# Causal attention inside a nine-stage kernel: one sequence at a time in bfloat16 parts, or three sequences in flight in float32 chunks

## Chip, cores, metric

One Trainium2 chip, one core. The metric is the device time of one execution in microseconds (us). The kernel is a single program of nine stages, which run one behind the other; the change is in the first, a causal attention.

## What is computed

The whole program is four layers; each adds two branches to the residual `x`. The stage that changes is the attention branch of layer 0, on 8 sequences of 512 tokens of width 128, with 16 heads of 8 columns each:

```python
k = (x @ Wk.T).reshape(b, t, h, s)      # x is the layer-normed input, b=8, t=512, h=16, s=8
q = (x @ Wq.T).reshape(b, t, h, s)
v = (x @ Wv.T).reshape(b, t, h, s)
k = _ln(k, kln_w, kln_b)                # a layer norm over the 8 columns of each head
q = _ln(q, qln_w, qln_b)
dot = jnp.einsum('bqhs,bkhs->bhqk', q, k) * scalefactor
dot = jnp.where(causal, -jnp.inf, dot)
attn = jax.nn.softmax(dot, axis=-1)
out = jnp.einsum('bhqk,bkhs->bqhs', attn, v).reshape(b, t, e)
return out @ Wu.T
```

The other stages (local attention, a state-space convolution, three mixtures of experts, a banded attention, a recurrent memory, a 4-bit feed-forward) stay as they are.

## The kernel before

The program names its tiles with a letter for the stage: A is the causal attention, L the local layers behind it, N the banded attention, K the convolution kernels that GpSimd builds. Each engine has its own instruction stream, in the order in which the code stands; engines wait for one another on named counters (`wait_ge`), and nothing reorders them. A stage is a block that ends when all engines have reached its end.

`causal_attention` first loads weights and constants and clears tiles, then opens one block. In it SyncE loads and stores for GpSimd, GpSimd runs `build_kernels` (for a much later stage), and TensorE, ScalarE and VectorE each run a hardware loop `Fori(0, B)` over the 8 sequences `b`. The last wait of a sequence and the first of the next chain them, so that one sequence is done before the next begins. Within a sequence:

- **Preparation.** Four transposes of the input (L360), the projection to k, q and v (L364), then on VectorE and ScalarE the layer norm of the heads (L484 to L513) and the splitting of k and q into three bfloat16 parts that are laid side by side in `kp` and `qp` (48 columns per head, L518 to L527, copies on ScalarE L462).
- **Turns.** 32 matmuls against the identity turn `kp`, 32 turn `qp` (L376), and ScalarE and VectorE copy them to `kT` and `qT` (L466, L531, L532).
- **Scores.** For each head `h`, four matmuls over the 48 rows give the scores of 128, 256, 384 and 512 keys (L393), each followed by one that adds the triangle mask (L394). VectorE takes the row maxima (L541). Two heads are in PSUM at a time.
- **Maxima.** The maxima are split into three parts, put into `qp` as three more columns, and `qp` is turned again (L544 to L550, L376).
- **Transposed scores and product.** For each head `st(h)` computes the scores with keys on partitions, the maximum already taken off (L410, L411), ScalarE the exponential (L472, three calls per head), and `av(h)` the product with V and a column of ones, a tile of 128 rows by 32 columns (L422).
- **End.** The 16 pieces are turned back (L434), divided by their sums (L557, L559), turned (L438), projected (L442) and added to `X` (L562).

After causal_attention, `network` runs `local_layers`, whose first instructions cannot start before the block has ended.

Of the kernel before, what the change touches and what calls it, by code (L numbers as in the profile page):

```python
# [6 lines left out]
P, B, T, D = 128, 8, 4, 128  # L7
# [277 lines left out]
AH, AD, PADH = 16, 8, 64  # L285
VPAD = 32
PARTS = 6 * AD

K_PARTS = {"h": (0, 3, 5), "m": (1, 4), "l": (2,)}
Q_PARTS = {"h": (0, 1, 2), "m": (3, 4), "l": (5,)}

def causal_attention(nc, X, XF, c, w, K):


    with ExitStack() as ctx:
# [3 lines left out]
        wcat = sb("wcat", [P, 384]); wu = sb("wu", [P, D]); hw = sb("hw", [P, 2, 2, AD])  # L301
        sd = sb("sd", [P, 4, 32]); nt = sb("nt", [P, 4, 32])
        tri = sb("tri", [P, 2, P], BF16); identb = sb("identb", [P, P], BF16)
        xb = sb("xb", [P, 4, D]); xT = sb("xT", [P, 512])
        s1 = sb("s1", [P, 4, 32]); cen = sb("cen", [P, 4, 32, AD]); sq = sb("sq", [P, 4, 32, AD]); vr = sb("vr", [P, 4, 32])
        kp = sb("kp", [P, 4, AH, PADH], BF16); qp = sb("qp", [P, 4, AH, PADH], BF16); nm = sb("nm", [P, 4, AH])
        kT = sb("kT", [P, 8, 512], BF16); qT = sb("qT", [P, 8, 512], BF16)
        Vp = sb("Vp", [P, 4, AH, VPAD]); OT = sb("OT", [P, 4, 512]); PT = sb("PT", [P, 2, 1536])
        rd = sb("rd", [P, 4, AH]); on = sb("on", [P, 4, AH, AD]); oT = sb("oT", [P, 512])
        psA = ps("psA", [P, 3072]); psB = ps("psB", [P, 1024])  # L310
        ident = c["ident"]
        S = {n: sem(n) for n in """loaded ones xb_ready x_turned xT_ready qkv_ready v_ready h_sum h_mean h_cen h_sq h_var h_eps h_dev h_newton h_rstd
          h_norm h_gain h_bias part_h rest_m part_m part_l repeated k_turned kT_ready q_turned qT_ready s_ready mx_done
          nm_h nm_m nm_parts q2_turned qT2_ready st_ready exp_done
          av_done o_kept ot_turned rd_ready on_ready o_turned oT_ready y_ready y_added""".split()}
        start_at_one(nc, S, "exp_done y_added mx_done x_turned av_done qkv_ready")
        with nc.Block() as block:
            @block.sync
            def _(sp):
                L = S["loaded"]  # L320
                for k, n in enumerate(("Wk", "Wq", "Wv")):
                    sp.dma_start(wcat[:, 128 * k:128 * k + 128], w[n + "T"]).then_inc(L, 16)
                sp.dma_start(wu[:], w["WuT"]).then_inc(L, 16)
                for k, n in enumerate(("kln", "qln")):
                    sp.dma_start(hw[:, k, 0, :], rows(w[n + "_w"])).then_inc(L, 16)
                    sp.dma_start(hw[:, k, 1, :], rows(w[n + "_b"])).then_inc(L, 16)
                sp.dma_start(tri[:], w["c_tri"]).then_inc(L, 16)
                sp.dma_start(identb[:], w["c_identb"]).then_inc(L, 16)
                sp.wait_ge(L, 160)
            @block.vector  # L330
            def _(v):
                nc.vector.memset(kp[:], 0.0)
                nc.vector.memset(qp[:], 0.0).then_inc(S["ones"], 1)
                nc.vector.memset(Vp[:], 0.0).then_inc(S["ones"], 1)
                v.wait_ge(S["ones"], 2)
                nc.vector.memset(Vp[:, :, :, AD:AD + 1], 1.0)
                nc.vector.memset(kp[:, :, :, PARTS:PARTS + 3], 1.0)
                v.wait_ge(S["loaded"], 160)
                nc.vector.tensor_scalar(hw[:, 1], hw[:, 1], float(AD) ** -0.5, None, ALU.mult)


        def lay(n):
            return {4: (0, 512), 3: (512, 384), 1: (896, 128), 2: (1024, 256)}[n]

        with nc.Block() as block:
# [9 lines left out]
            def _(pe):  # L355
                with pe.Fori(0, B) as b:
                    pe.wait_ge(S["xb_ready"], b + 1)
                    pe.wait_ge(S["exp_done"], b * 48 + 1)
                    for j in range(4):
                        m = nc.tensor.transpose(psA[:, j * P:(j + 1) * P], xb[:, j, :], ident[:])  # L360
                    m.then_inc(S["x_turned"], 1)
                    pe.wait_ge(S["xT_ready"], b + 1)
                    for j in range(4):
                        m = nc.tensor.matmul(psA[:, 512 * (j + 1):512 * (j + 1) + 384], xT[:, j * P:(j + 1) * P], wcat[:], start=True, stop=True)  # L364
                    m.then_inc(S["qkv_ready"], 1)
                    pe.wait_ge(S["v_ready"], b + 1)
                    pe.wait_ge(S["y_added"], b + 1)
                    pe.wait_ge(S["part_l"], 2 * b + 2)
                    pe.wait_ge(S["repeated"], b + 1)

                    def turn(src, half, turned):

                        for g in range(4 * half, 4 * half + 4):
                            tgt = psA[:, g * 512:g * 512 + 512] if g < 6 else psB[:, (g - 6) * 512:(g - 5) * 512]
                            for j in range(4):
# [191 lines left out]
def attention_consts():  # L567
    a = np.arange(128)
# [2016 lines left out]
```

## Time and profile before

| | |
|---|---|
| time, median of 3 runs | 8197.84 us (8193.8 to 8207.55) |
| profiled execution, own time | 8198.14 us |
| its span | 8196.3 us |
| TensorE matmul busy | 6489.1 us, 79% |
| VectorE busy | 4962.8 us, 61% |
| ScalarE busy | 2659.9 us, 32% |
| GpSimd busy | 2737.7 us, 33% |

The profile is of one execution. Busy shares are means over nine stages with different limits. The causal attention is the first sixth of the span: its block begins at about 50 us and its last instruction ends at 1323.75 us. TensorE's clock has two levels, 1.2 and 2.4 GHz; the profile gives the granted clock of a stretch as a share of the higher one.

### The profile page before, as it was taken

How to read it: one execution, taken by the hardware profiler on the slowest of the kernel's cores; microseconds unless marked ns; L12 is line 12 of the kernel's file. 1: busy time of each engine (PE TensorE's matmuls, PEld its weight loads, DVE VectorE, ACT ScalarE, POOL GpSimd, SP SyncE). 2: the span in 40 equal slices, each digit the busy share in tenths (PEclk: the TensorE clock that was granted, in tenths of full speed). 3: DMA queues.
4: the chain of work that ended last, by engine and by line, in shares of the span. 5: the costliest groups of instructions: out<-in, count | busy, mean ns of one | idle time of the engine just before them, and what ended most of it. 6: DMA issues, size and time to landing. Idle time of an engine off the chain costs nothing. (4 is left out here: it accounts for less than half of the span.)

```text
span 8196.3 us, 165027 instructions
## 1 busy us (share of the span) xinstructions
PE 6489.1 (79%) x67387; PEld 3658.0 (45%) x67387; DVE 4962.8 (61%) x7815; ACT 2659.9 (32%) x3814; POOL 2737.7 (33%) x1501
## 2 busy tenths in 40 slices
PE   4878877997997997997997996969996789835533
PEld 1333333554554554554554554845554544413422
DVE  5343343995995995995995993024345444454566
ACT  1222222553553553553553551024442221111111
POOL 6400002773773773773773770000000022200000
PEclk7767867999999999999998996569997799855555
DMA  0000000000000000000000002200000000000000
GB/s 13 2 0 0 0 0 23 10 8 22 10 8 21 10 9 21 10 9 21 10 9 21 10 9 77 102 25 0 0 0 4 20 0 0 0 7 0 3 0 10
DMA packets 164618, 103.56 MB, mean 13 GB/s; under 512 B 120547, under 2 KB 142834, under 8 KB 162866
## 3 DMA queue, kind: packets, MB, share of 16 engines
q1 hardware_dynamic: 164050, 94.96, 4.0%
q8 instruction: 482, 7.90, 0.4%
q14 instruction: 86, 0.70, 0.0%
HBM read 66.82 MB, written 2.42 MB: 8 GB/s over the span
## 5 line engine op out<-in xcount | busy, mean ns | idle before, releaser
L1026 POOL TENSOR_TENSOR Lrn<-Lss,Lmhalf 128x16 f32<-128x16 f32 x384 | 1119.2, 2915 | 539.4 <-DVE Lss L942 539.4
L782 PE MATMUL LpsT<-Luw,LxsT 128*32 128x512 f32 x6144 | 836.4, 606 | 58.7 <-issue 34.9
L1032 POOL TENSOR_TENSOR Lra<-Lra,Lrn 128x1024 f32<-128x1024 f32 x384 | 730.6, 1903 | 45.5 <-POOL Lrn L1026 30.4
L873 ACT ACTIVATE LU<-LpsT 128x512 f32<-128x512 f32 x768 | 456.4, 594 | 562.6 <-PE LpsT L782 562.5
L938 DVE TENSOR_REDUCE Lss<-Lsq 128x16 f32<-128x1024 f32 x384 | 466.2, 1214 | 158.8 <-ACT Lsq L869 155.3
L960 DVE TENSOR_TENSOR Lra<-Lra,Lrb 128x1024 f32<-128x1024 f32 x384 | 468.2, 1219 | 6.5
L1044 POOL TENSOR_TENSOR Lpr<-Lpr,Lrden 128x1024 f32<-128x1024 f32 x192 | 365.1, 1902 | 287.6 <-DVE Lrden L1004 287.6
L770 PE MATMUL LpsK<-Lwqk,LxsT 128*128 128x512 f32 x768 | 396.7, 641 | 48.9 <-ACT LkT L890 38.4
L815 PE MATMUL LpsO<-LU,LPT 128*32 128x128 f32 x12288 | 403.0, 275 | 30.7 <-DVE LPT L982 27.1
L803 PE MATMUL LpsU<-LkT,LqT 64*32 64x64 f32 x24576 | 426.3, 219 | 0.0
L1372 DVE SCALAR_TENSOR_TENSOR Ehg<-EpsUG,Egb,Eus 102x512 f32<-102x512 f32 x256 | 192.1, 750 | 385.6 <-ACT Eus L1307 358.7
L815 PEld LDWEIGHTS LpsO<-LU,LPT 128*32 128x32 f32 x12288 | 355.5, 111 | 156.8 <-issue 121.8
L1790 POOL TENSOR_TENSOR Cus<-Cus,Cgl 128x512 f32<-128x512 f32 x128 | 162.1, 1266 | 773.3 <-DVE Cus L1855 773.3
L770 PE MATMUL LpsQ<-Lwqk,LxsT 128*128 128x512 f32 x768 | 390.4, 632 | 36.1 <-ACT LqT L878 15.5
L803 PEld LDWEIGHTS LpsU<-LkT,LqT 64*32 64x32 f32 x24576 | 384.8, 109 | 63.0 <-issue 46.5
L643 POOL MEMSET Lmhalf<- 128x32 f32 x1 | 0.1, 124 | 1000.5 <-POOLq L24 1000.5
L554 DVE COPY AOT<-ApsB 128x512 f32<-128x512 f32 x32 | 22.1, 691 | 502.5 <-PE ApsB L422 502.5
L422 PE MATMUL ApsB<-APT,AVp 128*32 128x512 f32 (+3 forms) x1024 | 308.8, 453 | 0.0
L869 ACT ACTIVATE Lsq<-LpsK 128x1024 f32<-128x1024 f32 x192 | 196.7, 1024 | 304.0 <-PE LpsK L770 304.0
L770 PEld LDWEIGHTS LpsK<-Lwqk,LxsT 128*128 128x128 f32 x768 | 137.4, 198 | 327.9 <-ACT LkT L890 207.8
L472 ACT ACTIVATE APT<-ApsA 128x512 f32<-128x512 f32 (+1 forms) x384 | 174.3, 527 | 332.3 <-PE ApsA L411 332.3
L541 DVE TENSOR_REDUCE Anm<-ApsA 128x1 f32<-128x128 f32 (+3 forms) x512 | 215.4, 483 | 106.0 <-PE ApsA L394 106.0
(542 smaller groups left out, 13446.7 us busy)
## 6 DMA issues: line engine op xcount, KB each, us to landing
Rtoep<-Kernels SPq DMA_DIRECT2D x8, 4096.0 KB, 12.9
Lwqk<-L_ffn_Wqkv SPq DMA_DIRECT2D x7, 1024.0 KB, 5.0
Lxs<-XF SPq DMA_DIRECT2D x50, 128.0 KB
Lxs<-XF SPq DMA_DIRECT2D x50, 127.0 KB
LxsA<-LXA SPq DMA_DIRECT2D x48, 128.0 KB
LxsA<-LXA SPq DMA_DIRECT2D x48, 127.0 KB
LPT<-L_ffn_Wqkv SPq DMA_DIRECT2D x7, 512.0 KB, 5.8
Lpr<-L_ffn_Wo SPq DMA_DIRECT2D x7, 512.0 KB, 6.4
```

What stands on the lines that cost most here:

```text
L422: m = nc.tensor.matmul(psB[r:r + 32, (g % 2) * 512 + kj * P:(g % 2) * 512 + 512], Vp[:, kj, h, :], PT[:, h % 2, o:o + n], start=(kj == 0), ...
L541: m = nc.vector.tensor_reduce(nm[:, qi, h:h + 1], psA[:, o:o + n], AX.X, ALU.max, negate=True)
L770: m = nc.tensor.matmul(psX[:, n * 512:(n + 1) * 512], xsT[:, par, j, :], wqk[:, c0:c0 + 512], start=True, stop=True)
L782: m = nc.tensor.matmul(psT[32 * q:32 * q + 32, :], xsT[:, par, j, 32 * n:32 * n + 32], uw[:, q, :, :], start=True, stop=True, tile_positio ...
L803: m = nc.tensor.matmul(psU[32 * q:32 * q + 32, o:o + 64], qT[r:r + 64, hp, 32 * wd:32 * wd + 32], kT[r:r + 64, hp, 32 * wd:32 * wd + 64], ...
L815: m = nc.tensor.matmul(psO[32 * wd:32 * wd + 32, 0:D], PT[:, j % 2, o:o + 32], U[:, t, u, g * D:(g + 1) * D], start=(g == 0 and half == 1) ...
L873: nc.scalar.activation(U[:, j, n, :], psT[:], ACT.Copy).then_inc(S["u_copied"], 1)
L938: nc.vector.tensor_reduce(ss[:, 16 * s:16 * s + 16], sq[:, s * 1024:(s + 1) * 1024].rearrange("p (h d) -> p h d", d=LD), AX.X, ALU.add).th ...
L960: nc.vector.tensor_tensor(ra[:, s], ra[:, s], rb[:, s], ALU.add).then_inc(S[add], 1)
L1026: nc.gpsimd.tensor_tensor(rn[:, 16 * s:16 * s + 16], ss[:, 16 * s:16 * s + 16], mhalf[:, 16 * s:16 * s + 16], ALU.pow).then_inc(S["rn_read ...
L1032: nc.gpsimd.tensor_tensor(A, A, bcast(rn[:, 16 * s:16 * s + 16], 2, LD), ALU.mult).then_inc(S[nrm], 1)
L1044: nc.gpsimd.tensor_tensor(pr[:, j % 2], pr[:, j % 2], bcast(rden[:], 2, 64), ALU.mult).then_inc(S["p_ready"], 1)
```

## The change

`causal_attention` is written anew. What it computes stays.

- The hardware loops are gone; Python writes out eleven iterations `it` from -1 to 9 (`range(-1, B + 2)`), each of 12 steps `t`. In one iteration four sequences are at work: `new` is projected and normalised, `now` gets its scores and maxima, `old` its transposed scores, exponentials and product with V, `out` its division and output projection.
- q and k stay in float32. The projection yields them with the head's columns on partitions. The centring of the layer norm is folded into the weights (`wc`), the variance is a matmul with `mean`, the reciprocal deviation is spread back over the columns by matmuls (`spread`). `heads` writes four masked copies of q and k, `qm` and `km`: in copy `j`, each group of 32 partitions keeps head `j` of its four. So a score matmul works on 32 rows, and heads of different groups sit in different row groups of the array.
- Scores come in chunks, 24 for a sequence: two heads (`u`) at a time, in the one tile `psS` (two banks). By kind a chunk holds four blocks of 128 keys with the mask, then 384 and 128 keys, then 256. Transposed scores come in 12 chunks of the same kinds, four heads (`g`) at a time, in the one tile `psP` (four banks). Both tiles are single: a chunk waits until the one before has been taken (`s_taken`, `exp_done`).
- Everything else that needs PSUM goes through one bank `psM`, in a fixed order (`order`), counted by `m_full` and `m_free`.
- The negative maxima go into `nmp` and are turned by four transposes per `j`; VectorE adds them into `qm` (`add_max`), on a row where `km` holds a one.

```diff
-                with pe.Fori(0, B) as b:
...
+                def scores(b, n):
+                    j, a, kind = n // 6, n // 3 % 2, n % 3
+                    if 24 * b + n > 0:
+                        pe.wait_ge(S["s_taken"], 24 * b + n)
...
+                    if kind == 0:
+                        for u in range(2):
+                            nc.tensor.matmul(psS[:, u, :].rearrange("p (q k) -> p q k", q=4), identb[:], bcast(tri[:, 0, :], 1, 4), start=True, stop=True)
+                    for qi, k0, o, m in blocks(kind):
+                        for u in range(2):
+                            r = slice(64 * a + 32 * u, 64 * a + 32 * u + 32)
+                            last = nc.tensor.matmul(psS[:, u, o:o + m], qm[r, b % 3, j, qi * P:(qi + 1) * P], km[r, b % 3, j, k0 * P:k0 * P + m],
+                                                    start=(kind > 0), stop=True, skip_group_check=True, tile_position=(64 * a + 32 * u, 0))
+                    last.then_inc(S["s_ready"], 1)
...
+                def turned_scores(b, n):
+                    j, kind = n // 3, n % 3
+                    if 12 * b + n > 0:
+                        pe.wait_ge(S["exp_done"], 12 * b + n)
...
+                    for kj, q0, o, m in turned_blocks(kind):
+                        for g in range(4):
+                            r = slice(32 * g, 32 * g + 32)
+                            last = nc.tensor.matmul(psP[:, g, o:o + m], km[r, b % 3, j, kj * P:(kj + 1) * P], qm[r, b % 3, j, q0:q0 + m],
+                                                    start=(kind > 0), stop=True, skip_group_check=True, tile_position=(32 * g, 0))
+                    last.then_inc(S["st_ready"], 1)
...
+                for it in range(-1, B + 2):
+                    new, now, old, out = it + 1, it, it - 1, it - 2
+                    for t in range(12):
+                        if has(old) and t == 0:
+                            turn_max(old, 0)
+                        if has(now):
+                            scores(now, 2 * t)
+                        if has(old) and t in (2, 5, 8):
+                            turn_max(old, (t + 1) // 3)
+                        if has(old):
+                            turned_scores(old, t)
+                        if has(old) and t > 0 and t % 3 == 2:
+                            mix(old, t - 1)
+                        if has(now):
+                            scores(now, 2 * t + 1)
+                        if has(old) and t > 0 and t % 3 < 2:
+                            mix(old, t - 1)
+                        if has(new):
...
+                def exponential(b, n):
+                    act.wait_ge(S["st_ready"], 12 * b + n + 1)
...
+                    nc.scalar.activation(PT[:, n % 2, :, 0:cols], psP[:, :, 0:cols], ACT.Exp).then_inc(S["exp_done"], 1)
...
+                def maxima(b, n):
...
+                    if kind == 0:
+                        m = nc.vector.tensor_reduce(nA[:, j, g, :], psS[:].rearrange("p u (q k) -> p u q k", q=4), AX.X, ALU.max, negate=True)
+                    if kind == 1:
+                        nc.vector.tensor_reduce(nO[:, j, g, 2], psS[:, :, 0:384], AX.X, ALU.max, negate=True)
+                        m = nc.vector.tensor_reduce(nO[:, j, g, 0], psS[:, :, 384:512], AX.X, ALU.max, negate=True)
+                    if kind == 2:
+                        m = nc.vector.tensor_reduce(nO[:, j, g, 1], psS[:, :, 0:256], AX.X, ALU.max, negate=True)
+                    m.then_inc(S["s_taken"], 1)
...
+                def newton(b):
+                    v.wait_ge(S["sd_ready"], b + 1)
+                    nc.vector.reciprocal(sf, sf).then_inc(S["newton"], 1)
...
+                    for t in range(12):
+                        if has(old) and t == 0:
+                            add_max(old, 0)
+                        if has(now):
+                            maxima(now, 2 * t)
+                        if has(old) and t in (2, 5, 8):
+                            add_max(old, (t + 1) // 3)
+                        if has(now):
+                            maxima(now, 2 * t + 1)
+                        if has(new) and t == 4:
+                            inverse(new)
+                        if has(new):
+                            if t == 5:
+                                newton(new)
+                            if t == 6:
+                                normalise(new, 0)
...
+                        if has(out):
+                            if t in (5, 8, 9, 10):
+                                divide(out, (5, 8, 9, 10).index(t))
```

On TensorE before, in the middle of a sequence, one head's transposed scores (AkT against AqT, then the mask Atri, into the score tile ApsA) stand ahead of the product of the head before (the exponentials APT with AVp, into ApsB):

```order
L410 MATMUL ApsA<-AqT,AkT 128x512 [waits Aexp_done]
L411 MATMUL ApsA<-Atri,Aidentb 128x128
L410 MATMUL ApsA<-AqT,AkT 128x384
L411 MATMUL ApsA<-Atri,Aidentb 128x128
L410 MATMUL ApsA<-AqT,AkT 128x256
L411 MATMUL ApsA<-Atri,Aidentb 128x128
L410 MATMUL ApsA<-AqT,AkT 128x128
L411 MATMUL ApsA<-Atri,Aidentb 128x128
L417 REGISTER_ALU
L422 MATMUL ApsB<-APT,AVp 32x512 [waits Aexp_done]
```

On TensorE of the change, the second step of an iteration with `now` and `old` at work (ApsS holds scores, ApsP transposed scores, ApsO the product, ApsM everything else):

```order
L446 MATMUL ApsS<-Akm,Aqm 128x256 [waits As_taken]
L446 MATMUL ApsS<-Akm,Aqm 128x256
L464 MATMUL ApsP<-Aqm,Akm 128x384 [waits Aexp_done]
L464 MATMUL ApsP<-Aqm,Akm 128x384 x3
L464 MATMUL ApsP<-Aqm,Akm 128x128 x4
L442 MATMUL ApsS<-Atri,Aidentb 128x512 [waits As_taken]
L442 MATMUL ApsS<-Atri,Aidentb 128x512
L446 MATMUL ApsS<-Akm,Aqm 128x128 x8
L477 MATMUL ApsO<-APT,AV 32x128 [waits Am_free,Aexp_done]
L477 MATMUL ApsO<-APT,AV 32x128 x15
L380 MATMUL ApsM<-AxT,Awc 128x512 [waits Am_free]
```

So scores of one sequence, transposed scores and product of the one before, and a projection of the one behind now alternate on TensorE, where whole phases of one sequence stood behind each other.

On VectorE of the change, around the layer norm's reciprocal deviation (Asd, Ant, Arx) of sequence `new`, in step 4 to 6 of an iteration:

```order
L613 TENSOR_REDUCE AnA<-ApsS 128x8 [waits As_ready]
L639 TENSOR_SCALAR Avr<-ApsM 128x128 [waits Am_free,Am_full]
L615 TENSOR_REDUCE AnO<-ApsS 128x2 [waits As_ready]
L616 TENSOR_REDUCE AnO<-ApsS 128x2
L618 TENSOR_REDUCE AnO<-ApsS 128x2 [waits As_ready]
L644 RECIPROCAL Asd<-Asd 128x128 [waits Asd_ready]
L646 TENSOR_TENSOR Ant<-Asd 128x128 [waits Anewton]
L648 TENSOR_TENSOR Ant<-Ant,Avr 128x128 [waits Anewton]
L650 TENSOR_SCALAR Ant<-Ant 128x128 [waits Anewton]
L652 TENSOR_TENSOR Arx<-Asd,Ant 128x1024 [waits Anewton]
L613 TENSOR_REDUCE AnA<-ApsS 128x8 [waits As_ready]
```

Here the preparation, which stood alone ahead of the scores, has moved between the maxima of another sequence, and the next maximum (the last row) stands behind five instructions and a wait for ScalarE (`sd_ready`).

## Rows read from the trace of the kernel before

**Rows 1.** The page: span, and busy time of each engine.

```profile
span 8196.3 us, 165027 instructions
PE 6489.1 (79%) x67387; PEld 3658.0 (45%) x67387; DVE 4962.8 (61%) x7815; ACT 2659.9 (32%) x3814; POOL 2737.7 (33%) x1501
```

**Rows 2.** Timeline (start, length, engine, line): stage's first and last instruction, two sequence starts.

```profile
50.32 1.28 ACT L449 ACT_TABLE_LOAD   x1 [50.32 <-PEq L317]
...
404.18 1.11 PE L360 MATMUL ApsA<-ident,Axb 128*128 128x128 f32 x4 [0.25 <-ACT Axb L449]
...
558.23 1.11 PE L360 MATMUL ApsA<-ident,Axb 128*128 128x128 f32 x4
...
1323.06 0.69 DVE L562 TENSOR_TENSOR X<-ApsB,X 128x512 f32 x1 [3.62 <-PE ApsB L442]
```

**Rows 3.** Busy time by stretch of sequence 2, PE to POOL, then granted clock.

```profile
404.18:426.65 22.47, 5.53 (x13) 2.98 (x14) 14.93 (x25) 6.36 (x10) 0.00 (x0) 0.58 0.00 0
437.99:476.00 38.01, 38.01 (x127) 13.14 (x127) 25.25 (x60) 0.00 (x0) 0.00 (x0) 0.50 0.00 0
486.20:547.00 60.80, 60.80 (x241) 23.81 (x241) 2.07 (x3) 20.46 (x46) 0.00 (x0) 0.93 0.00 0
```

**Rows 4.** Timeline, TensorE passes: product with V at both clock levels, transposes.

```profile
180.75 3.98 PE L422 MATMUL ApsB<-APT,AVp 128*32 128x512 f32 x8
186.26 2.34 PE L422 MATMUL ApsB<-APT,AVp 128*32 128x512 f32 x8
397.48 1.97 PE L434 MATMUL ApsA<-ident,AOT 128*128 128x128 f32 x16 [0.78 <-DVE AOT L554]
```

**Rows 5.** Timeline, banded attention: mask and four-row-group scores, matmuls and weight loads.

```profile
6243.23 0.81 PE L1478 MATMUL NpsS<-Nband,Nidentb 128*128 128x384 bf16 x4
6243.97 2.00 PE L1482 MATMUL NpsS<-NkT,Nqb 32*128 32x48 f32 x64
6243.97 1.88 PEld L1482 LDWEIGHTS NpsS<-NkT,Nqb 32*128 32x128 f32 x64 [0.32 <-issue]
```

**Rows 6.** Groups by line and shape, VectorE, 370 to 1325 us (busy, mean ns).

```profile
L541 DVE TENSOR_REDUCE Anm<-ApsA 128x1 f32<-128x512 f32 x96 | 65.2, 679 | 0.0
L541 DVE TENSOR_REDUCE Anm<-ApsA 128x1 f32<-128x256 f32 x96 | 39.8, 414 | 0.0
L484 DVE TENSOR_REDUCE As<-ApsA 128x128 f32<-128x1024 f32 x6 | 7.3, 1224 | 22.2 <-PE ApsA L364 22.2
L505 DVE TENSOR_TENSOR Acen<-Acen,Asd 128x1024 f32<-128x1024 f32 x6 | 7.3, 1225 | 0.2
L495 DVE RECIPROCAL Asd<-Asd 128x128 f32<-128x128 f32 x6 | 5.7, 952 | 3.8 <-ACT Asd L455 3.8
L559 DVE TENSOR_TENSOR Aon<-ApsA,Ard 128x512 f32<-128x512 f32 x7 | 4.8, 691 | 0.2
L499 DVE TENSOR_TENSOR Ant<-Ant,Avr 128x128 f32<-128x128 f32 x6 | 1.8, 292 | 0.2
```

**Rows 7.** The same groups for ScalarE.

```profile
L472 ACT ACTIVATE APT<-ApsA 128x512 f32<-128x512 f32 x206 | 111.8, 594 | 267.1 <-PE ApsA L411 267.1
L466 ACT ACTIVATE AqT<-ApsA 128x2048 bf16<-128x2048 f32 x12 | 22.5, 1877 | 296.6 <-PE ApsA L376 296.6
L455 ACT ACT_TABLE_LOAD x6 | 7.7, 1283 | 0.1
L451 ACT ACTIVATE Asq<-Acen 128x1024 f32<-128x1024 f32 x6 | 6.3, 1056 | 50.7 <-DVE Acen L488 50.7
```

**Rows 8.** Timeline, hand-offs between TensorE and VectorE at a sequence's end.

```profile
399.48 0.56 DVE L557 RECIPROCAL Ard<-ApsA 128x64 f32<-128x64 f32 x1 [2.06 <-PE ApsA L434]
400.07 0.69 DVE L559 TENSOR_TENSOR Aon<-ApsA,Ard 128x512 f32<-128x512 f32 x1
400.82 0.66 PE L438 MATMUL ApsB<-ident,Aon 128*128 128x128 f32 x4 [1.38 <-DVE Aon L559]
```

**Rows 9.** GpSimd's build (groups, timeline end); VectorE in 50 to 212 us.

```profile
L124 POOL TENSOR_TENSOR Ktmp<-Kpw 128x4096 f32 x5 | 53.9, 10783 | 4.7 <-DMA KDm<-L_attn_Dm 3.0 <-POOL Kpw L131 1.7
324.05 0.19 POOL L162 TENSOR_TENSOR Kkpad<-Kkpad,KDm 128x1 f32<-128x1 f32 x1
L509 DVE TENSOR_TENSOR Acen<-Acen,Ahw 128x512 f32<-128x512 f32 x2 | 15.8, 7952 | 0.0
```

**Rows 10.** Busy time by stretch, granted clock: banded attention and local layers.

```profile
6287.00:6325.00 38.00, 32.64 (x739) 24.31 (x727) 22.14 (x13) 12.59 (x20) 0.00 (x0) 0.91 0.01 3
1395.00:1500.00 105.00, 98.89 (x1754) 52.03 (x1756) 99.20 (x110) 56.01 (x73) 79.86 (x35) 1.00 0.04 10
```

More of the change, by code:

```diff
@@ new lines, in turn_out, with project_out @@
+                def turn_out(b):
+                    misc("ot", b)
+                    for qi in range(4):
+                        m = nc.tensor.transpose(psM[:, qi * P:(qi + 1) * P], on[:, qi, :], ident[:])
+                    m.then_inc(S["m_full"], 1)
+                def project_out(b):
+                    misc("y", b)
+                    for j in range(4):
+                        m = nc.tensor.matmul(psM[:, j * P:(j + 1) * P], oT[:, j * P:(j + 1) * P], wu[:], start=True, stop=True)
+                    m.then_inc(S["m_full"], 1)
@@ new lines, in keep_out @@
+                def keep_out(b):
+                    full("ot", b)
+                    nc.scalar.activation(oT[:], psM[:], ACT.Copy).then_inc(S["m_free"], 1)
+                keep_weights()
+                for it in range(-1, B + 2):
+                    new, now, old, out = it + 1, it, it - 1, it - 2
+                    for t in range(12):
+                        if has(old):
+                            exponential(old, t)
+                            if t > 0 and t % 3 == 0:
+                                keep_o(old, t // 3 - 1)
+                        if has(new):
+                            if t == 0:
+                                keep_x(new)
+                            if t == 1:
+                                keep_qk(new, 0)
+                            if t == 2:
+                                keep_qk(new, 1)
+                            if t == 3:
+                                keep_v(new)
+                            if t == 5:
+                                deviation(new)
+                            if t == 7:
+                                heads(new, 0, "qm_ready")
+                            if t == 8:
+                                heads(new, 1, "km_ready")
+                        if has(out) and t == 10:
+                            keep_out(out)
+                    if has(old):
+                        keep_o(old, 3)
@@ new lines, in add @@
+                def add(b):
+                    full("y", b)
+                    nc.vector.tensor_tensor(xv[:, b], psM[:].rearrange("p (j c) -> p j c", j=4), xv[:, b], ALU.add).then_inc(S["m_free"], 1)
+                for it in range(-1, B + 2):
+                    new, now, old, out = it + 1, it, it - 1, it - 2
+                    for t in range(12):
+                        if has(old) and t == 0:
[8 more added lines that the diff above has]
+                            inverse(new)
+                        if has(new):
+                            if t == 5:
+                                newton(new)
+                            if t == 6:
+                                normalise(new, 0)
+                            if t == 7:
+                                normalise(new, 1)
+                        if has(out):
+                            if t in (5, 8, 9, 10):
+                                divide(out, (5, 8, 9, 10).index(t))
+                            if t == 11:
+                                add(out)
+                    if has(now):
+                        join_maxima(now)
@@ L2556 @@
     s = stages["L0_attn"]
[L2557 removed]
+    s.update({n + "T": t(s[n].T) for n in ("Wv", "Wu")}, **{n + "N": s[n] for n in ("Wk", "Wq")}, **attention_consts(), **identb)
     x = s.pop("x")
```

433 lines of the change are left out of this document (214 added, 219 removed).

## Prediction

> **What bounds the kernel now.** I read the page first: no engine is busy throughout [rows 1], so the stage has to be read by itself. The timeline gives its bounds: ScalarE's first instruction starts at 50.32, the last addition ends at 1323.06 + 0.69 = 1323.75 us [rows 2]. That is 1273.4 us for 8 sequences, 159 each; sequence 2 takes 558.23 - 404.18 = 154.05. Nothing of the next stage starts earlier, so what the stage loses or gains goes one to one into the total. The stretches of sequence 2 [rows 3] say what ends last where. In the first 22.5 us TensorE works 5.5 us and waits for the layer norm and the splitting on VectorE and ScalarE. In the 38 us of scores TensorE is busy without a gap, at a granted clock of 0.50, the lower level. In the 60.8 us of transposed scores and products it is busy without a gap again, at 0.93. The remaining 33 us are turns, copies and the end. So one sequence is a chain of phases; in two of them TensorE is the limit, in the others one engine waits for another.
>
> **What the change removes.** The chain itself. All 8 x 154 to 159 us go, and the price of the new order stands in their place. I build it from one period of three steps (one `j`: six score chunks, three turned chunks, three products), at the higher clock level.
>
> Prices. A float32 matmul is two passes: the four products of one head stand as 8 instructions and last 2.34 us, of which the last pass takes 0.27 [rows 4]; the other 2432 columns give 0.85 ns each. 16 transposes in 1.97 us give (1.97 - 0.27) / 15 = 0.113 per pass of 128 columns, its 128-column weight load included [rows 4]. Four row groups at once do occur, in the banded attention: 64 passes of 48 columns in 2.00 us, 16 rounds of four, so (2.00 - 0.27) / 15.5 = 0.112 per round, hardly more than one pass [rows 5]. I take a round of 128 columns, in two or four row groups, as 0.113, 256 as 0.22, 384 as 0.33. The bfloat16 mask pass of 512 columns is 0.21 (four of 384 in 0.81 with the run-out [rows 5]). Where the kind of weights changes I add 0.1. Chunks of scores by kind: S0 = 0.2 + 2 x 0.21 + 4 x 2 x 0.113 = 1.5; S1 = 0.1 + 2 x 0.33 + 2 x 0.113 = 1.0; S2 = 0.1 + 2 x 0.22 = 0.55. Turned: T0 = 0.2 + 4 x 0.21 + 0.9 = 2.0, T1 = 1.0, T2 = 0.55. Products: M0 = M1 = 0.92, M2 = 0.48. Maxima on VectorE [rows 6]: R0 (1024 elements) 1.22; R2 (512) 0.68; R1 = 768 elements, between the two rows, 0.95, and 256, 0.41, less an overlap of 0.08: 1.28. Exponentials on ScalarE, by the copies of like size [rows 7]: 1.88 for 2048 elements, 1.06 for 1024. From the last column of a chunk to the engine that takes it 0.2 (run-out 0.16, hand-off 0.03), back to TensorE 0.06 [rows 8].
>
> The period. `psS` is single, so S, maxima, S, maxima alternate; TensorE does T and M meanwhile. Step 0: S0 to 1.5, T0 to 3.5 (R0 1.7 to 2.92 is hidden behind it), S1 to 4.5, M2 to 4.98, wait for R1 (4.7 to 5.98). Step 1: S2 6.04 to 6.6, T1 to 7.6 (the exponential of T0 ended at 5.58), S0 to 9.1, M0 to 10.02, wait for R0 (9.3 to 10.52). Step 2: S1 10.58 to 11.58, T2 to 12.13, M1 to 13.05, S2 13.12 to 13.68, R2 to 14.56. So 14.62 us, TensorE at work for 12.0 of them, and 58.5 us for four periods. ScalarE, with 4.8 us of exponentials in a period and about 3.5 of other things, is never last.
>
> Additions per iteration, where they do not fit into the waits of 1.06, 0.56 and 0.94 us. Three turns of maxima between S and T: 1.5, and 0.9 more where the first waits until ScalarE has copied q out of `psM`. The q projection +0.4, the variance (16 passes, bound by their weight loads) +1.3, the spreads +0.65. VectorE's five instructions of `newton`, 0.95 + 0.29 + 0.29 + 0.23 + 1.22 with hand-offs 3.8 [rows 6], and the division behind it hold up the next R0, queued behind them on VectorE, and for it S1 on TensorE: +2.4. `turn_out` waits for a division that waits for R0: +1.4. At an iteration's end the projection, `add`, `join_maxima` and the first turn of maxima stand in a row: +2.2. Sum 10.75: 69.3 us. For dips of the clock I add 2: 71.
>
> The rest. Preparation now hides behind other sequences, except the first (it = -1), which has no cover: projections 6.0, transposes 1.7, v 2.8, variance 3.5, root with its table load 1.6 [rows 7], newton 3.0, spreads 5.8, masked copies 2.5, weights 2.5, hand-offs 1.6, all at the lower clock: 31. GpSimd's build runs until 324 us, and VectorE's SBUF-to-SBUF operations are drawn out by it: L509 took 7.95 us in that time and 0.69 takes a like one later [rows 6, 9]. That is 14 for it = -1 (45 in all) and 10 for the next three. it = 0 has scores alone; the nearest row is the score stretch at 0.50 [rows 3], so S0 + S1 + S2 = 2.8 + 1.8 + 0.96, maxima 3.2, hand-offs 0.8: 9.6, times 8, with newton 82. it = 8 has T and exponentials alone, 4 x (3.55 + 4.8 + 0.8) and the turns of maxima: 42. it = 9: 11. The block before grows by about 1.2 us (one longer memset, four more loads).
>
> Sum: 51.5 + 45 + 82 + 7 x 71 + 10 + 42 + 11 = 738.5 for the stage's end, 585 earlier than 1323.75. The profiled execution took 8198.14, within 0.3 us of the median of the runs: 8198 - 585 = **7613 us**.
>
> **The rivals.**
>
> *Weight loads that are not hidden in row groups.* The score passes of before pay theirs: in the stretch of scores TensorE's 38 us hold more than the passes' columns [rows 3]; the float32 products and the row groups of rows 4 and 5 don't. With 0.107 more per pass S0 = 2.4, S1 = 1.4, S2 = 0.75, T0 = 2.9, T1 = 1.4, T2 = 0.75, and the same chain gives 19.1 us: 86 per iteration, 7740 us in all. The Trainium skill (TensorE: Matmul & The Clock Gate, section "The mechanism") states this rule: a weight load overlaps running matmuls only when the row group differs. The trace does not bear it out for float32: 64 passes with 64 loads in 2.00 us leave 0.112 for a load and a pass that follow each other in one group. Chance 0.14. The same page (section "Measured speedup vs the span model") measured 3.07 times for four row groups, not four; by that the turned chunks would add an estimated 20 us, some 7633.
>
> *The lower clock throughout.* Nearest against it are the stretches that the stage will resemble: float32 products 0.93 [rows 3], banded row groups 0.91, local layers 1.00 [rows 10]. For it: the scores of before stayed at 0.50 while TensorE had no gap, and score chunks use 64 rows of 128, not many more than the 48 there. Then S 2.8, 1.8, 0.96, T 3.6, 1.8, 1.0, M 1.8, 1.8, 0.95; TensorE has 22 us of work in a period and 6 of other things, no wait is left, and an iteration takes 117: 7 x 46 + 15 more, 7950. Chance 0.09.
>
> *Slower than before: the code itself.* The loops are written out, so each instruction is fetched anew. An iteration holds about 800 passes and 800 weight loads; the stage reaches its old length only if an iteration takes (1323.75 - 51.5 - 45 - 82 - 10 - 42 - 11) / 7 = 155 us, 97 ns per instruction, and is slower from there (at 165 us, 8270). Against it: the banded attention is written out too, and 128 instructions went by in 2.00 us, 16 ns each [rows 5]. Chance 0.03.
>
> *Less waiting than I count*, the additions nearly all hidden: 58.5 + 4 per iteration, 7550 or below. Chance 0.08.
>
> **How the numbers follow.** Forecast, 7560 to 7690: 0.62. Load rival 0.14, clock rival 0.09, hidden additions 0.08, code rival 0.03; 0.04 for stalls that I have not thought of, mostly between 7700 and 8150, 0.01 of it at no change. The range reaches from 7535 to the load rival and mixtures of it with a clock that dips often, 7840, and leaves out the clock rival, the code and half of the unknown. A run tells 0.2% (16 us) from no change. Faster 0.96, within 0.2% 0.01, slower 0.03.
>
> **What would show it.** The next stage's first instructions near 740 us. Steady iterations of 66 to 76 us; a period of three steps near 15, with VectorE's maxima waiting for TensorE at S0 and TensorE for maxima at S1 and S2. A granted clock above 0.9 from the second iteration on and 0.5 in it = 0. Turned chunks T0 in 2 us; if they take 2.9, the load rival holds. The longest wait of VectorE near `sd_ready`. The prediction is wrong if an iteration takes over 80 us, if the masks cost as much as the scores, or if ScalarE ends last.

## The result, and the profile after

The changed kernel took 7587.49 us (median of 4 runs, 7582.08 to 7590.94) beside 8195.82 for the kernel before: a ratio of 0.9255, 95% interval 0.9239 to 0.9271. The prediction was 7613. The profiled execution took 7582.08, 616.1 less than that of before. On the page, TensorE's and VectorE's busy time both fell, and the number of instructions rose [rows 1]:

```profile
span 7580.3 us, 168274 instructions
PE 6063.5 (80%) x69591; PEld 3578.7 (47%) x69599; DVE 4780.1 (63%) x7415; ACT 2629.6 (35%) x3566; POOL 2735.4 (36%) x1501
```

The stage now ends with the addition that starts at 710.74, at 711.43 instead of 1323.75 [rows 2]. That is 612.3 us of the 616.1. An iteration can be bounded by VectorE's last instruction of it (`join_maxima`, L627). Busy time by these stretches (length, then PE, PEld, DVE, ACT, POOL, granted clock, DMA), from it = -1 to it = 9, with it = 2, 5, 6 and 7 left out:

```profile
51.20:83.90 32.70, 16.25 (x53) 11.51 (x54) 8.20 (x8) 12.42 (x18) 28.79 (x7) 1.00 0.02 5
83.90:173.80 89.90, 63.01 (x288) 38.24 (x288) 37.84 (x42) 10.82 (x16) 81.50 (x51) 0.65 0.00 0
173.80:244.60 70.80, 64.91 (x768) 41.73 (x768) 33.72 (x47) 33.07 (x33) 49.99 (x126) 0.94 0.01 2
...
315.40:385.70 70.30, 66.56 (x796) 42.88 (x796) 35.52 (x56) 33.39 (x34) 8.58 (x5) 0.98 0.02 6
385.70:454.80 69.10, 64.98 (x796) 42.30 (x796) 35.56 (x55) 33.61 (x35) 0.00 (x0) 1.00 0.01 2
...
658.10:700.40 42.30, 33.81 (x508) 20.68 (x508) 5.64 (x14) 21.52 (x18) 0.00 (x0) 0.96 0.01 2
700.40:711.40 11.00, 6.25 (x28) 4.47 (x28) 2.87 (x10) 1.11 (x2) 0.00 (x0) 0.69 0.00 0
```

A steady iteration takes 69.1 us when the clock stays up, and TensorE is busy for 64.98 of them: TensorE's work is the bound, VectorE and ScalarE are half idle. (The clock of 1.00 in the first row has no record behind it: the two passes of a projection take 2.05 us there and 1.13 in the steady state.) TensorE's timeline in that iteration, with four of its seven waits (in brackets, with what they are for) and one S0, T0, S1 and M2:

```profile
385.83 0.63 PE L408 MATMUL ApsM<-ident,Anmp 128*128 128x128 f32 x4 [0.54 <-DVE Anmp L627]
...
392.30 0.48 PE L446 MATMUL ApsS<-Akm,Aqm 32*128 32x256 f32 x2 [0.81 <-DVE AnO L616]
392.33 0.59 PE L464 MATMUL ApsP<-Aqm,Akm 32*128 32x384 f32 x2
392.62 0.38 PE L446 MATMUL ApsS<-Akm,Aqm 32*128 32x256 f32 x2
...
402.56 0.59 PE L442 MATMUL ApsS<-Atri,Aidentb 128*128 128x512 bf16 x2
403.08 1.16 PE L446 MATMUL ApsS<-Akm,Aqm 32*128 32x128 f32 x16
404.18 1.04 PE L460 MATMUL ApsP<-Atri,Aidentb 128*128 128x512 bf16 x4
405.14 1.17 PE L464 MATMUL ApsP<-Aqm,Akm 32*128 32x128 f32 x32
406.14 1.03 PE L446 MATMUL ApsS<-Akm,Aqm 32*128 32x384 f32 x8
407.10 0.64 PE L477 MATMUL ApsO<-APT,AV 128*32 128x256 f32 x8
407.67 1.16 PE L385 MATMUL ApsM<-Awv,AxT 128*128 128x128 f32 x8
...
424.70 1.14 PE L446 MATMUL ApsS<-Akm,Aqm 32*128 32x384 f32 x8 [1.35 <-DVE AnA L613]
...
448.94 0.66 PE L421 MATMUL ApsM<-ident,Aon 128*128 128x128 f32 x4 [0.68 <-DVE Aon L667]
```

From start to start S0 takes 1.62, T0 1.96, S1 0.96, M2 0.57. Behind M2 no wait for maxima is left, since the projection of v stands there. All waits of the iteration: 0.54, 0.81, 1.35 (behind `newton`), 0.68, and 0.21, 0.21, 0.24 that are not shown, 4.04 us. The rows at 392 show one thing that the order of the code does not say: two passes of the turned chunk (L464) start at 392.33, ahead of the last two passes of the score chunk (L446, 392.62), which stand before them in the code. So passes of TensorE do not all start in the order of the code.

In it = 0 a wait of another size stands. Timeline of GpSimd, VectorE's newton there, the maximum behind it, and the score chunk that waits for it:

```profile
126.27 7.96 POOL L128 TENSOR_TENSOR Ktmp<-Ktmp 128x2048 f32<-128x2048 f32 x3
126.68 4.20 DVE L646 TENSOR_TENSOR Ant<-Asd 128x128 f32<-128x128 f32 x1
...
130.91 2.35 DVE L648 TENSOR_TENSOR Ant<-Ant,Avr 128x128 f32<-128x128 f32 x1
...
135.49 1.22 DVE L613 TENSOR_REDUCE AnA<-ApsS 128x8 f32<-128x1024 f32 x1
136.76 2.08 PE L446 MATMUL ApsS<-Akm,Aqm 32*128 32x384 f32 x8 [7.87 <-DVE AnA L613]
```

The first of GpSimd's three products there takes about 4.5 us, the second 2.3: each of the two multiplications ends 0.15 us behind one of them. The same two multiplications last 0.29 us each in every iteration after GpSimd's build has ended.

### The profile page after: what moved, and what is told of

It is laid out like the page before. It is cut to its first block and busy times, and to the rows that moved or that the text cites. A ratio compares the mean times of both kernels' runs of the same rounds, so it can differ in the third digit from the quotient of the medians.

```text
span 7580.3 us, 168274 instructions
## 1 busy us (share of the span) xinstructions
PE 6063.5 (80%) x69591; PEld 3578.7 (47%) x69599; DVE 4780.1 (63%) x7415; ACT 2629.6 (35%) x3566; POOL 2735.4 (36%) x1501
## 5 line engine op out<-in xcount | busy, mean ns | idle before, releaser
L958 PE MATMUL LpsO<-LU,LPT 128*32 128x128 f32 x12288 | 382.7, 275 | 30.2 <-DVE LPT L1125 27.7
L1415 PE MATMUL EpsUG<-ExT,Eup 128*102 128x512 f32 x512 | 273.7, 617 | 7.2 <-DVE Ehg L1515 4.7
L913 PEld LDWEIGHTS LpsQ<-Lwqk,LxsT 128*128 128x128 f32 x768 | 133.0, 193 | 297.6 <-ACT LqT L1021 149.7
L1094 DVE TENSOR_TENSOR Lra<-LpsK,Ltab 128x1024 f32<-128x1024 f32 x192 | 233.9, 1218 | 55.1 <-ACT Lsq L1012 55.1
L1416 PE MATMUL EpsUG<-ExT,Egp 128*102 128x512 f32 x512 | 268.5, 607 | 0.0
```

What stands on the lines that cost most here:

```text
L913: m = nc.tensor.matmul(psX[:, n * 512:(n + 1) * 512], xsT[:, par, j, :], wqk[:, c0:c0 + 512], start=True, stop=True)
L958: m = nc.tensor.matmul(psO[32 * wd:32 * wd + 32, 0:D], PT[:, j % 2, o:o + 32], U[:, t, u, g * D:(g + 1) * D], start=(g == 0 and half == 1) ...
L1415: nc.tensor.matmul(psUG[0:FQ, n % 2, 0, :], up[:, e, k * FQ:(k + 1) * FQ], xT[:], start=True, stop=True).then_inc(S["u_ready"], 1)
L1416: nc.tensor.matmul(psUG[0:FQ, n % 2, 1, :], gp[:, e, k * FQ:(k + 1) * FQ], xT[:], start=True, stop=True).then_inc(S["g_ready"], 1)
```

## Experiments

Totals are compared by their ratio to the kernel before, which ran beside them (medians of 8189 to 8197 in the four groups). Their intervals are about 11 us to either side, so smaller differences between two experiments are not settled by the totals. Where a few us matter I use the stage's end in the profile (711.4 in the change): what follows it took 6871 us in the change and 6862 to 6881 us in the profiled executions of e3, e4, e6 to e9, e11 and e12, from stages that did not change. But it is the end of one execution, and the executions of one of these kernels differ by 4 to 34 us.

**e1: the order undone, the arithmetic kept.**

```diff
+        plan = [tuple(b if r == role else -1 for r in range(4)) for b in range(B) for role in range(4)]
...
-                for it in range(-1, B + 2):
-                    new, now, old, out = it + 1, it, it - 1, it - 2
+                for new, now, old, out in plan:
```

> The four roles of an iteration are taken one after the other for one sequence (all of new, then now, old, out, then the next sequence); chunks, float32 row groups and instructions stay as in the change. Theory A, the gain is the overlap of sequences: preparation costs about 28 us (it = -1 took 32.7, with 1.7 for weights and some 4 from GpSimd), the scores 79 at the lower clock (a pair of heads took 9.86 at the end of it = 0), the turned chunks and products 42 (it = 8), the end 11: 160 per sequence, stage end near 1340, total 8150 to 8300, no faster than the kernel before. Theory B, the gain is the cheaper arithmetic in row groups, the overlap only hides the rest: with the higher clock the scores take 57 and a sequence 138, total near 7950 or below. If it stays under 7750, the order hardly matters.

Measured 8204.79 us, ratio 1.0017 (1.0008 to 1.0027). A sequence takes 160.5 us, the stage ends at 1340.2. So, one sequence at a time, the float32 row groups, the folded layer norm and the short chunks are together worth nothing, slightly less than nothing: without the new order none of the gain is left. In the new order the row groups do count (e2). What the old arithmetic would take in the new order, no run shows. Timeline of a score chunk, its maximum and the next chunk; then busy time of the stretch of a sequence's scores:

```profile
907.10 2.08 PE L447 MATMUL ApsS<-Akm,Aqm 32*128 32x128 f32 x16
909.23 1.23 DVE L612 TENSOR_REDUCE AnA<-ApsS 128x8 f32<-128x1024 f32 x1 [3.15 <-PE ApsS L447]
910.51 2.08 PE L447 MATMUL ApsS<-Akm,Aqm 32*128 32x384 f32 x8 [1.33 <-DVE AnA L612]
```

```profile
878.00:966.00 88.00, 54.68 (x258) 32.19 (x258) 27.49 (x36) 7.13 (x9) 0.00 (x0) 0.50 0.00 0
```

TensorE waits 1.33 us for each maximum, and works at the lower level between: the 16 passes take 2.08 where they take 1.16 in the change.

**e5: the same, with the waits filled.** To tell hidden waits from the higher clock, passes that nobody reads stand in them.

```diff
+                def filler(n):
+                    for i in range(n):
+                        nc.tensor.matmul(psP[:, i % 4, :].rearrange("p (q k) -> p q k", q=4), identb[:], bcast(tri[:, 0, :], 1, 4), start=True, stop=True)
...
                             scores(now, 2 * t)
+                            filler(4)
```

> The kernel of e1 (one sequence after the other, 160.5 us each, the scores at the lower clock), with mask passes that nobody reads in TensorE's waits of preparation and scores. It separates the two things that the overlap brings, hidden waits and the higher clock. Theory A, the level follows the gaps: the scores fall from 79 us to 57 (by the pieces at the higher level), a sequence to 134 to 140, total 7960 to 8030: of the 91 us per sequence that the overlap gains, about 23 are clock and 68 hidden work. Theory B, the fill costs what it gives: a sequence stays at 158 or more, total above 8170.

Measured 7993.3, ratio 0.9757 (0.9742 to 0.9771); a sequence takes 131 us. The stretch with preparation and scores now has 0.95, and the chunk's 16 passes take 1.16 again:

```profile
875.16 1.16 PE L447 MATMUL ApsS<-Akm,Aqm 32*128 32x128 f32 x16
876.25 1.04 PE L471 MATMUL ApsP<-Atri,Aidentb 128*128 128x512 bf16 x4
877.65 1.14 PE L447 MATMUL ApsS<-Akm,Aqm 32*128 32x384 f32 x8 [0.36 <-DVE AnA L620]
```

```profile
835.00:931.50 96.50, 81.50 (x544) 41.89 (x541) 33.66 (x51) 16.31 (x22) 0.00 (x0) 0.95 0.00 1
```

Of the 617 us between e1 and the change, 211 (8204.8 - 7993.3) come back with these unread passes alone, by the clock; 406 need the overlap.

**e2: order within a chunk.**

```diff
-                    for kj, q0, o, m in turned_blocks(kind):
-                        for g in range(4):
+                    for g in range(4):
+                        for kj, q0, o, m in turned_blocks(kind):
```

(and the same in `scores`)

> Within a chunk all blocks of one head stand before those of the next, so passes that follow each other share their row group; number of instructions and work stay. Theory A, passes of different row groups run at the same time and this is what makes the chunks cheap: a round of four costs 0.125 us now, four passes in one group 0.107 each, so T0 3.4 us in place of 1.0 (masks apart), T1 3.4 for 1.04, T2 1.7 for 0.64, S0 1.7 for 1.09, S1 1.7 for 0.97, S2 0.85 for 0.64: 9 us more per period, 36 per iteration, total 7820 to 7900. Theory B, loads are hidden only by another row group: another 0.1 per pass on top, T0 above 5 us and total above 8050. Theory C, the order in a chunk doesn't matter: 7587.

Measured 7727.15, ratio 0.9437 (0.942 to 0.9454): none of the three. Timeline of an S0, most of a T0, and a T1; then busy time by stretch:

```profile
451.26 1.71 PE L446 MATMUL ApsS<-Akm,Aqm 32*128 32x128 f32 x16
...
453.87 2.48 PE L464 MATMUL ApsP<-Aqm,Akm 32*128 32x128 f32 x29
...
459.17 1.16 PE L464 MATMUL ApsP<-Aqm,Akm 32*128 32x384 f32 x16
```

```profile
310.00:380.00 70.00, 64.34 (x454) 44.12 (x453) 28.58 (x38) 20.88 (x21) 14.07 (x6) 0.63 0.02 6
380.00:430.00 50.00, 48.54 (x429) 33.15 (x423) 20.34 (x31) 16.67 (x17) 0.00 (x0) 0.85 0.00 1
```

T1 (two matmuls per head in a row) is as fast as before; only S0 and T0, with four in a row, suffer, 1.71 for 1.16 and above 2.4 for 1.17. So heads overlap across row groups when four passes of one group stand together, and lose at least part of it over eight; T1's passes are also longer (384 columns for 128), and no run tells number and length apart. An iteration at the full clock takes 77.8 us, 8.7 more (4 x 1.3 + 8 x 0.55 = 9.6, less the waits that it fills). The rest is clock: the three iterations before 471 take 90 to 104 us, with TensorE hardly idle and the granted clock at 0.63 and 0.85 in the two last rows.

**e3: TensorE's waits at the start filled** (filler as in e5, in it = -1 and it = 0 alone).

> In it = -1 and it = 0 TensorE gets mask passes of 512 columns whose result nobody reads, in the places where it waits (four behind each score chunk of it = 0). Theory A, the gaps there keep TensorE at the lower clock level, and that is why it = 0 took 90 us: without gaps the clock rises in it = -1 or early in it = 0, which then takes about 65 us, and it = -1 some 25: stage 25 to 35 us shorter, total 7550 to 7565. Theory B, the level does not follow the gaps, or it = 0 is bound by maxima and the newton step: no gain, and four passes at the lower level last 1.7 us where the wait was 1.3: 5 to 20 us longer, 7590 to 7610.

Measured 7558.78, ratio 0.9235 (0.9222 to 0.9248), the stage's end 705.7. The clock did follow (0.87 in it = 0, whose 16 passes in a chunk take 1.16 us in place of 2.08), but it = 0 fell from 90 to 82 only. Its busy time, then the timeline of VectorE, GpSimd and TensorE:

```profile
84.30:166.20 81.90, 59.15 (x384) 32.02 (x384) 48.09 (x42) 10.82 (x16) 75.99 (x37) 0.87 0.00 1
```

```profile
116.31 10.61 DVE L656 TENSOR_TENSOR Ant<-Asd 128x128 f32<-128x128 f32 x1
...
116.16 10.60 POOL L124 TENSOR_TENSOR Ktmp<-Kpw 128x4096 f32 x1 [0.41 <-POOL Kpw L131]
...
137.07 2.08 PE L446 MATMUL ApsS<-Akm,Aqm 32*128 32x384 f32 x8 [18.94 <-DVE AnA L623]
```

A multiplication of 0.29 us starts 0.15 behind GpSimd's 10.6 us one and ends with it. newton holds up TensorE for 18.94 us, and the clock falls again. Earlier score chunks had moved newton to a worse moment of GpSimd's. The total lies in theory A's range, but by the two ratios it is 16 us below the change's, and the stage's end in this execution (7569.84, 11 us above the median of the five) is 5.7 us earlier: both less than A's 25 to 35, since newton took back what the clock gave.

**e6: GpSimd's long rounds moved.**

```diff
-    with g.Fori(0, 5) as i:
+    for i in range(5):
+        if i in (0, 2):
+            g.wait_ge(newtons, 1 + i // 2)
```

> The change itself, but GpSimd's five long rounds of the build (20 us each) wait: two start behind the layer norm's reciprocal deviation of sequence 0, three behind that of sequence 1. Theory A, VectorE's short SBUF operations there stand still while GpSimd works: the five of newton last 3.4 us in it = -1 and it = 0 in place of 6.5 and 9.8, it = 0 falls from 90 to 83 and the stage ends 8 to 12 us earlier (712 to 700), total 7574 to 7581. Theory B, the hold-up only moves to another operation, newton of sequence 2 above all: within 3 us of the change.

Measured 7585.54, ratio 0.9258 (0.9245 to 0.9271), the stage's end 716.1: theory B, if in another place than I had named. The first two newtons are free of it and it = 0 ends 8 us earlier; but the build's last long products now meet newton of it = 3, whose iteration takes 79.4:

```profile
337.37 8.79 POOL L124 TENSOR_TENSOR Ktmp<-KCu,KBv 128x4096 f32<-128x4096 f32 x1
...
346.24 7.98 POOL L128 TENSOR_TENSOR Ktmp<-Ktmp 128x2048 f32<-128x2048 f32 x3
...
346.34 4.51 DVE L650 TENSOR_TENSOR Ant<-Ant,Avr 128x128 f32<-128x128 f32 x1
```

**e4: no mask ahead of the maxima** (the two mask passes of `scores` go, `start=True` for all).

> Leaves out the triangle mask in the scores from which the maxima are taken (a maximum over more keys is subtracted, which cancels in the quotient); the turned chunks keep theirs. Theory A, TensorE's work bounds an iteration (65 of 69 us): two passes of 0.265 less in each of 8 chunks, 4.2 us per iteration less what returns as waits for maxima: an iteration of 65 to 66.5, stage 25 to 35 shorter, total 7553 to 7563. Theory B, the row of chunk, maxima, chunk with the holds of VectorE bounds it and TensorE waits in other places: under 10 us, 7577 or more.

Measured 7565.82, ratio 0.9241 (0.9229 to 0.9254), the stage's end 701.9, between the two theories. Busy time by stretch of two of its iterations, and of a piece of an earlier one:

```profile
388.00:453.60 65.60, 60.90 (x780) 41.26 (x780) 35.60 (x56) 33.65 (x35) 0.00 (x0) 1.00 0.01 2
453.60:521.90 68.30, 64.03 (x780) 42.72 (x780) 35.63 (x56) 33.68 (x35) 0.00 (x0) 0.95 0.01 1
...
264.40:281.50 17.10, 17.10 (x148) 11.02 (x139) 8.43 (x14) 5.49 (x6) 12.38 (x27) 0.60 0.00 1
```

At the full clock an iteration gives theory A's 65.6. But the clock falls more often, behind the short passes of the variance above all (the third row begins there: these passes stand at 265.15), and takes most of the 3.5 us back: 0.95 in the next iteration.

**e7 and e8: two places of the order.** e7 puts every product behind the second score chunk, e8 every turn of the maxima ahead of the first.

```diff
-                        if has(old) and t > 0 and t % 3 == 2:
-                            mix(old, t - 1)
...
-                        if has(old) and t > 0 and t % 3 < 2:
+                        if has(old) and t > 0:
```

```diff
-                        if has(old) and t == 0:
-                            turn_max(old, 0)
+                        if has(old) and t in (0, 2, 5, 8):
+                            turn_max(old, (t + 1) // 3)
```

> All products with V stand behind the second score chunk of their step; in the change those of every third step stand between the turned chunk and the second score chunk. Theory A, that product covers the maxima: without it the first score chunk after it waits 0.6 us more, in each period one such place: with chunks and maxima as in the trace 1.7 us per iteration, stage 10 to 13 longer, total 7597 to 7601. Theory B, TensorE has other work there (misc passes) and nothing shows: 7587 within 4.

> The turn of the maxima stands ahead of the first score chunk in all four places of an iteration (VectorE's addition ahead of the maxima too); in the change three of the four stand between score chunk and turned chunk. Theory A, between the two TensorE works while VectorE adds: moved ahead, the turned chunk still has a score chunk as cover, but the addition delays the maxima of that chunk's predecessor by nothing and the turn waits for the bank psM that a copy still holds: 1 us per place, 3 per iteration, stage 18 to 22 longer, 7605 to 7610. Theory B, the place is worth nothing: 7587 within 4.

e7: 7591.79, ratio 0.9269 (0.9256 to 0.9282), the stage's end 721.6, 10.2 later. e8: 7618.17, ratio 0.9294 (0.9279 to 0.9309), the stage's end 743.7, 32 later. Both places are worth something, in e8 more than expected (its five runs lie between 7599 and 7633). Waits in e7 (first row, the one that a product covered) and e8, and busy time by stretch of two of e8's iterations:

```profile
458.31 0.70 PE L446 MATMUL ApsS<-Akm,Aqm 32*128 32x256 f32 x4 [0.96 <-DVE AnO L614]
```

```profile
419.63 0.66 PE L408 MATMUL ApsM<-ident,Anmp 128*128 128x128 f32 x4 [1.18 <-ACT Aqc L536]
```

```profile
406.50:477.40 70.90, 64.57 (x796) 42.12 (x796) 35.81 (x56) 33.58 (x35) 0.00 (x0) 1.00 0.01 2
477.40:552.70 75.30, 70.43 (x796) 45.20 (x796) 35.77 (x56) 33.54 (x35) 0.00 (x0) 0.91 0.01 2
```

At the full clock the iterations take 70.0 and 70.9, 0.9 and 1.8 more than the change's 69.1: the waits as such, 6 and 13 us in seven iterations. The rest, 4 of 10 us and 19 of 32, are iterations at 0.91 to 0.95 (0.80 once in e8).

**e11: newton shortened** (its three small instructions go, a copy replaces the product).

> The change without the refinement of the reciprocal deviation: after the reciprocal VectorE copies it over the columns, three instructions fewer; the Newton step is left out. Theory A, the prediction's term: newton holds VectorE for 3.8 us and costs TensorE 2.4 per iteration; in the trace the wait is 1.35, of which 1.0 goes with the three instructions, and in it = -1 and it = 0 the hold-up by GpSimd goes too (3 and 6 us): stage 14 to 18 shorter, total 7570 to 7576. Theory B, the hold-up by GpSimd moves to the copy that is left: 5 to 9 shorter, 7579 to 7583.

Measured 7569.46, ratio 0.9235 (0.9221 to 0.9249), the stage's end 703.5. That is 7.9 us earlier in the one profiled execution, theory B's amount; the total is 16 us below the change's by the two ratios, theory A's, with an interval that holds both. Which of the two it is stays open. it = 0 ends 9 us earlier. The wait of 1.35 is gone from the steady iterations, but two of them are

```profile
375.20:444.20 69.00, 66.22 (x796) 42.82 (x796) 34.12 (x53) 33.53 (x35) 0.00 (x0) 0.98 0.01 2
444.20:517.60 73.40, 70.81 (x796) 45.26 (x796) 34.23 (x53) 33.55 (x35) 0.00 (x0) 0.91 0.01 2
```

long: the same work takes 66.2 and 70.8 us of TensorE where it took 64.98. Again the clock took back what the wait gave, here without any pass less on TensorE. Why it falls more often in this order is open.

**e9, e10, e12: put together.** e9 has e3's fill, e4's missing mask, and GpSimd held as in e6 and once more, ahead of the two last products (`g.wait_ge(newtons, 5)`). e10 adds passes in the steady iterations; e12 is e9 with the mask.

> The fill passes of e3 at the start, no mask ahead of the maxima as in e4 (that mask is left out; the larger maximum cancels in the quotient), and GpSimd's long rounds held until no newton step is near: two rounds behind newton of sequence 0, three behind that of sequence 1, the last two long products behind that of sequence 4. Theory A, what e3, e4 and e6 showed each adds up: it = -1 29 us, it = 0 66, seven iterations 65 to 69, the rest 52: stage end near 665, 46 earlier than in the change, total 7535 to 7548. Theory B, the clock takes it back: e4 had iterations at 0.86 to 0.95 where the change had 0.98 to 1.00, and with fewer passes of the full array the level falls more often: total 7553 to 7565.

> The kernel of e9 with two mask passes of 384 columns behind the 16 short passes of the variance, and two of 512 in the wait ahead of the first turn of the maxima, in each iteration; nobody reads them. Theory A, the granted clock falls behind these two places since TensorE streams little there: without the falls every steady iteration takes about 66 us at 1.00, 5 to 12 us less in all than e9. Theory B, the falls come from elsewhere (the lighter score chunks themselves): 0.5 us more per iteration, 2 to 5 us more than e9.

> The kernel of e9 with the mask ahead of the maxima put back, so that it computes exactly what the change does: fill passes in it = -1 and it = 0, and GpSimd's long rounds held away from newton. Theory A, what e9 gained lies mostly in the two iterations at the start: it = -1 27 us and it = 0 about 60 (e9: 57.7 from its first score chunk), then seven iterations like those of the change, 484: stage end 677 to 683, some 31 earlier than in the change. Theory B, the lighter score chunks carried e9 (seven iterations 472 in e9): stage end 690 or later. Total: stage end plus 6866 (what e3, e4 and e9 took behind it, 6863 to 6866): 7543 to 7549 by A.

e9: 7522.01, ratio 0.9179 (0.9166 to 0.9191), the stage's end 666.6 where 665 was forecast. e12: 7550.15, ratio 0.9209 (0.9196 to 0.9222), the stage's end 682.9. Both beat the change. Of the 44.8 us by which e9's stage ends earlier, e12 keeps 28.5, and these lie at the start: it = -1 and it = 0 together take 94 us in e12 where they took 123. From e9 the first score chunk of it = 0, the rest of that iteration from 84.0 on, and two later iterations; it = 0 lasts from 76.25 to 141.7, 65 us:

```profile
76.25 1.16 PE L446 MATMUL ApsS<-Akm,Aqm 32*128 32x128 f32 x16 [2.99 <-ACT Akm L565]
```

```profile
84.00:141.70 57.70, 51.26 (x332) 28.05 (x328) 29.25 (x39) 10.33 (x16) 52.69 (x15) 0.93 0.00 1
...
347.80:420.20 72.40, 69.79 (x780) 46.61 (x780) 35.47 (x55) 33.30 (x34) 1.73 (x3) 0.86 0.02 6
420.20:485.70 65.50, 60.89 (x780) 41.30 (x780) 35.52 (x55) 33.58 (x35) 0.00 (x0) 1.00 0.01 2
```

e10: the stage ends at 668.1, 1.5 later than in e9, and its iterations still have 0.87 to 1.00: theory B, the passes at those two places don't hold the clock. Its total, 7571.47 (ratio 0.9237), is 49 above e9: the local layers behind, the same code, took 3734 us from first to last instruction in its trace and 3688 in that of e9. That is outside the change, and stays open.

## Why the prediction was right, by its steps

- **One to one into the total:** right. 612.3 of the 616.1 us lie in the stage.
- **A price of its own for the new order, with the old chain gone:** right, and e1 shows that without the new order nothing is gained. The prediction's prices of row groups held: S0 1.5 said, 1.62 found; T0 2.0, 1.96; S1 1.0, 0.96 to 1.07; M0 0.92, 1.01; a period's passes 12.0, about 12.6.
- **The steady iteration:** 69.3 without the clock's falls, 69.1 found; but the two inner terms were mis-sized against each other. The prediction had 10.2 us of waits for maxima (2.56 per period) and 10.75 of additions, as if the passes through `psM` cost only where they do not fit. They cost their whole time, about 14.6 (64.98 less 4 x 12.6), and in return fill the waits, of which 4.04 are left. TensorE's work bounds the iteration, not the chain of chunk and maxima. That the sum was met to 0.2 us is luck: waits 6 us too high stand against passes and additions 6 too low.
- **newton, +2.4:** 1.35 in the steady state. In e11's profile this wait is gone, and its iterations 1 to 7 still take 485.8 us together, beside 484.3 in the change.
- **Falls of the clock, +2 per iteration:** 70.8, 70.8, 70.3, 69.1, 69.1, 70.3 in it = 1 to 6, about 1 above 69.1 on the mean.
- **GpSimd, 14 in it = -1 and 10 later:** mis-sized. it = -1 lost about 3.4 (newton's three small instructions take 4.2 instead of 0.8; 32.7 us in all, 45 said), it = 0 about 6.7, later iterations nearly nothing. The row of 7.95 us [rows 9] is no rate but the mean of two meetings: in the trace of before the two instructions take 10.97 and 4.94 us, and each ends 0.56 us behind a GpSimd product of 11.42 and of 4.79 us, so what held them could be read there; e3 and e6 show that the term is 0 to 19 us, by the moment.
- **it = 0, 82:** 90, 7.87 of it that one wait. it = 8 and 9, 42 and 11: 42.3 and 11.0.
- **The rivals:** T0 lasts 1.96, not 2.9, so loads in row groups are hidden; the clock is 0.94 or more from it = 1 to it = 8; code that is not looped did not hold TensorE up (64.98 of 69.1 busy); the additions are not hidden.
- **The signs:** VectorE's wait near `sd_ready` was 0.4, not its longest (1.9, for a score chunk). And "the masks cost as much as the scores" was a bad sign: T0's masks take 0.96 and its scores 1.00, as the prediction's own prices (0.84 and 0.9) had it.

The sum for the stage's end came out 27 us high (738.5 for 711.4): it = -1 by 12, the seven iterations behind it = 0 by 13, and the 10 set aside for GpSimd behind it = -1 by 2, since it = 0 took 8 of them.

## What to carry to other kernels

Where a chain of phases is replaced by a pipeline, price one steady round as the whole work of its busiest engine plus the few waits that nothing fills, and price filling and emptying apart, since that is where waits and a lower clock remain. A third of what the overlap gained here came back with TensorE's clock alone (e5), so test whether unread passes in the waits give it; and a wait taken away may be returned as clock, so read the granted clock of each round before putting a small loss or gain down to the wait. Keep another engine's long SBUF instructions out of the moment in which a short chain of VectorE holds up everybody.

## What the hardware did that I had not expected

- A VectorE multiplication of 128 x 128 (0.29 us) stood until GpSimd's running instruction ended: 10.61 us in e3 (beside a product of 10.60), 4.51 in e6 and 4.20 in the change (beside products of about 4.5). The Trainium skill (SBUF — State Buffer, section "SBUF: two separate sides") states the rule: the two engines share a pair of ports as an exclusive lock, and an operation of VectorE with two SBUF inputs waits for the whole instruction of GpSimd that holds it, if that one reads SBUF. These traces agree; the prediction had priced a mean slowdown, where the lock makes the cost hang on the moment.
- Row groups overlap even when two matmuls of one head follow each other (T1, 1.16 us in e2), but less over four (T0 above 2.4 for 1.17). And a pass can start ahead of one that stands before it in the code (392.33 and 392.62 in the change).
- The granted clock fell to 0.60 for 17 us with TensorE busy throughout (e4), and was 0.63 on the mean of 70 us with TensorE busy for 64 (e2).
